# A gather, scan and store pipeline of seven passes: forward turns two groups ahead, scaling three ahead

### What does this kernel compute?

```python
# layer 0 (three times): GCN with edge weights
f = (h.reshape(n, C, D) * norm_out) @ ch_w[l]
agg = segment_sum(f[src] * edge_w, dst)
x = relu(agg * norm_in + ch_b[l])
# layer 1: e = relu((x[dst]-x[src]) @ theta + x[src] @ phi); out = segment_max(e, dst)
# layer 2: attention, 8 heads
# layer 3 (three times): e as in layer 1, agg = segment_max(e, src), batch norm, relu
```

### What does the change do?

`forth` runs with lead 2 instead of 1, and `scale` with lead 3 instead of 2. Since `forth` is listed ahead of `hither`, PE's sequence at step s becomes forth(s+2), hither(s), and ScalarE's scale(s+3), evac(s). The ranks keep lead 1 for `flip` and 0 for `meet`, both behind `hither`.

The source counts' prefix in e0 moves from groups 1, 3, 5 to groups 33, 35, 37. The setup makes two more key rows and stores them to DRAM, where nothing reads them, and an iota column that nothing reads. The histogram scans of e0 read their factor of one from PSUM instead of SBUF. The store loop of SyncE is emitted by `pipelined` with the same order.

```diff
-                    pipelined(NG, SETS, eng, *early, (forth, 1), (hither, 0), *late, flat=flat)
+                    pipelined(NG, SETS, eng, *early, (forth, 2), (hither, 0), *late, flat=flat)
...
-                    scaling = [(scale, 2)] if weighted else []
+                    scaling = [(scale, 3)] if weighted else []
                     pipelined(NG, SETS, eng, *early, *scaling, (evac, 0), *late, flat=flat)
...
-                    if g == 1:
+                    if g == 33:
                         starts(count_src, start_src)
-                    if g == 3:
+                    if g == 35:
                         spread_both(1, count_src, start_src)
-                    if g == 5:
+                    if g == 37:
                         numbers(1, 1)
...
-                        c.inc(eng.tensor_tensor_scan(HIST[0:HI, :, lo], ones[0:HI, 0:1].broadcast_to([HI, ET]),
+                        c.inc(eng.tensor_tensor_scan(HIST[0:HI, :, lo], hd[0:HI, 256:257].broadcast_to([HI, ET]),
...
-                    if g in (1, groups + 2):
-                        eng.wait_ge(summed, 1 if g == 1 else 2)
+                    if g in (33, groups + 2):
+                        eng.wait_ge(wmoved, len(turns))
+                        eng.wait_ge(summed, 1 if g == 33 else 2)
...
+                    c.link(eng.tensor_scalar(key_rows_i, rows_i[:, 0], LO.bit_length() - 1, None, ALU.arith_shift_right))
+                    c.link(eng.tensor_copy(key_rows[:, 0], key_rows_i))
+                    c.link(eng.tensor_scalar(key_rows_i, rows_i[:, 0], LO - 1, None, ALU.bitwise_and))
+                    c.link(eng.tensor_copy(key_rows[:, 1], key_rows_i))
+                    eng.sem_inc(masks, 1)
```

More of the change, by code:

```diff
@@ L209, in build @@
         ident = sb("ident", [P, P])
+        iota_p = sb("iota_p", [P, 1])
         identb = sb("identb", [P, P], BF16)
@@ L246, in build @@
         flag_src = dram("flag_src", [EP, 1])
+        src_keys = dram("src_keys", [2, EP], BF16)
         count_src, start_src = sb("count_src", [HI, LO]), sb("start_src", [HI, LO])
@@ L275, in setup @@
             part = E % P
-            rows_w, zero_w, masks_w, misc = carve(
-                TURNED, ((5 * 4, P), F32), ((4 * ET,), F32), ((2, 4, P), BF16), ((2 * RW + P,), F32))
+            rows_w, zero_w, masks_w, keys_w, misc = carve(
+                TURNED, ((5 * 4, P), F32), ((4 * ET,), F32), ((2, 4, P), BF16), ((2, 4, P), BF16), ((2 * RW + P,), F32))
             rows_i = rows_w[0:CH, 0:8, :].bitcast(I32).rearrange("p (s c) e -> p s c e", s=2)
             rows_f = rows_w[0:CH, 8:20, :].rearrange("p (s c) e -> p s c e", s=3)
-            mask_rows = masks_w[0:CH]
+            mask_rows, key_rows = masks_w[0:CH], keys_w[0:CH]
+            key_rows_i = rows_w[0:CH, 8:12, :].bitcast(I32)
             zero = zero_w
@@ L285, in setup @@
             prev_f = misc[0:CH, RW + D + P // 2 + 4:RW + D + P // 2 + 8]
-            key_tmp, iota_i, fc, ch, fcb, fcb_wide, hot, added, XT, TMP, spread = carve(
+            key_tmp, iota_i, fc, ch, fcb, fcb_wide, hot, added, XT, TMP, spread, iota_pi = carve(
                 WORK, ((2, ET), I32), ((ET,), I32), ((LAYERS * 2, D), F32), ((LAYERS * 2, D), F32), ((LAYERS * 2,), F32),
                 ((LAYERS * 2, P), F32), ((2 * HB * (HI + LO),), BF16), ((HB, LO), F32), ((NODE_UNROLL, D), F32),
-                ((NODE_UNROLL, D), F32), ((P,), F32))
+                ((NODE_UNROLL, D), F32), ((P,), F32), ((1,), I32))
             oh_hi = hot[:, 0:2 * HB * HI].rearrange("p (s a w b) -> p s a w b", s=2, b=2, w=HI)
@@ L313, in _ @@
                     eng.iota(iota_i[:, :], pattern=[[1, ET]], base=0, channel_multiplier=0).then_inc(zeroed, 1)
+                    eng.iota(iota_pi, pattern=[[0, 1]], base=0, channel_multiplier=1).then_inc(zeroed, 1)
                     eng.memset(rows_f[:, 2], 0.0).then_inc(padded, 1)
@@ L318, in _ @@
                     eng.memset(X[:, NT - 1, :], 0.0).then_inc(padded, 1)
-                    eng.wait_ge(zeroed, 3)
+                    eng.wait_ge(zeroed, 4)
                     eng.affine_select(out=ident[:, :], in_=ident[:, :], compare_op=ALU.not_equal, fill=1.0,
@@ L327, in _ @@
                     eng.memset(spread[0:HI, 0:4 * NT], 0.0).then_inc(zeroed, 1)
-                    eng.wait_ge(zeroed, 4)
+                    eng.wait_ge(zeroed, 5)
                     eng.affine_select(out=spread[0:HI, 0:4 * NT], in_=spread[0:HI, 0:4 * NT], compare_op=ALU.not_equal, fill=1.0,
@@ L334, in _ @@
                     eng.memset(low_sent, LOW).then_inc(zeroed, 1)
-                    eng.wait_ge(zeroed, 8)
+                    eng.wait_ge(zeroed, 9)
                     eng.memset(sent[0:1, D + HEADS:RW], LOW).then_inc(zeroed, 1)
@@ L384, in _ @@
                                a["L3_gnn_betas"].rearrange("(o l) d -> o (l d)", o=1), LAYERS * D)
-                    eng.wait_ge(zeroed, 9)
+                    eng.wait_ge(zeroed, 10)
                     eng.dma_start(flag_src.rearrange("(p c) o -> p (c o)", p=P), zero[:, 0:ET]).then_inc(row_stored, 16)
@@ L399, in _ @@
                         eng.dma_start(row[:, 0:EP].rearrange("o (c p e) -> p (o c) e", c=4, e=P), mask_rows[:, k]).then_inc(row_stored, 16)
+                    eng.wait_ge(masks, 4)
+                    for k in range(2):
+                        eng.dma_start(src_keys[k:k + 1, :].rearrange("o (c p e) -> p (o c) e", c=4, e=P), key_rows[:, k]).then_inc(row_stored, 16)
                     for k in range(NT // u):
@@ L404, in _ @@
                     eng.wait_ge(rest_in, 80)
-                    eng.wait_ge(row_stored, 208)
+                    eng.wait_ge(row_stored, 240)
                     eng.wait_ge(stored, NT // u * 16)
@@ L481, in _ @@
                     c = Count(eng, chain)
-                    eng.wait_ge(zeroed, 3)
+                    eng.wait_ge(zeroed, 4)
+                    c.inc(eng.tensor_copy(iota_p[:, :], iota_pi))
                     c.inc(eng.tensor_copy(iota_b[:, :], iota_i[:, 0:P]))
@@ L742, in extras @@
                         c.link(eng.reciprocal(norm_in[:, :], norm_in[:, :]))
+                        c.link(eng.tensor_copy(hd[0:HI, 256:257], ones[0:HI, 0:1]))
                     if groups + 9 <= g < groups + 9 + LO:
                         lo = g - (groups + 9)
-                        c.inc(eng.tensor_tensor_scan(HIST[0:HI, :, lo], ones[0:HI, 0:1].broadcast_to([HI, ET]),
+                        c.inc(eng.tensor_tensor_scan(HIST[0:HI, :, lo], hd[0:HI, 256:257].broadcast_to([HI, ET]),
                                                      HIST[0:HI, :, lo], start_src[:, lo:lo + 1], ALU.mult, ALU.add))
@@ L757, in extras @@
                         last.then_inc(dmade, 1)
-                    if g in (1, groups + 2):
-                        eng.wait_ge(summed, 1 if g == 1 else 2)
+                    if g in (33, groups + 2):
+                        eng.wait_ge(wmoved, len(turns))
+                        eng.wait_ge(summed, 1 if g == 33 else 2)
                         eng.matmul(wp[0:HI, 0:1], before[0:HI, 0:HI], small[:, LO - 1:LO], start=True, stop=True).then_inc(above, 1)
-                    if g in (3, groups + 4):
-                        eng.wait_ge(spread_sem, 1 if g == 3 else 2)
+                    if g in (35, groups + 4):
+                        eng.wait_ge(spread_sem, 1 if g == 35 else 2)
                         for k in range(2):
@@ L1189, in store @@
                         eng.sem_inc(o_free, 1)
[L1191 to L1199, removed]
+                    early, late = beside_on("sync", eng)
+                    pipelined(NG, SETS, eng, *early, (lambda g, q, turn: store(g, q), 0), *late, flat=flat)
                     if "sync_end" in side:
```

### What did one profiled run look like?

The page is one execution under the profiler, slowest core; times in us unless marked ns, Lnnn a source line. Parts: engine busy times, 40 slices in busy tenths (PEclk is TensorE's granted clock), DMA queues, the critical chain, the costliest instruction groups (busy, mean ns, idle before and its releaser), DMA issues. The chain is left out here.

```text
span 5601.6 us, 78920 instructions
## 1 busy us (share of the span) xinstructions
PE 3522.5 (63%) x18564; PEld 2837.5 (51%) x18564; DVE 3331.8 (59%) x7488; ACT 1870.9 (33%) x4237; POOL 3320.6 (59%) x3471
## 2 busy tenths in 40 slices
PE   6665667777777776676655666165556555565652
PEld 5655556555556655554443344155544455454551
DVE  6986545554455555899947777644444444444444
ACT  3555445444345544222223333132221222122221
POOL 4777555554455554477646666347762777537771
PEclk8787767777777778899957777577777777778675
DMA  3888556665466662588728998258871888448881
GB/s 111 243 239 230 161 161 173 175 172 153 128 172 174 174 174 82 160 234 233 219 74 236 244 249 240 69 157 236 237 222 58 228 236 237 138 134 236 237 236 55
DMA packets 951880, 1026.09 MB, mean 183 GB/s; under 512 B 299639, under 2 KB 830385, under 8 KB 951769
## 3 DMA queue, kind: packets, MB, share of 16 engines
q1 hardware_dynamic: 788584, 581.90, 35.0%
q0 software_dynamic: 163184, 442.91, 30.3%
HBM read 573.05 MB, written 449.15 MB: 182 GB/s over the span
## 5 line engine op out<-in xcount | busy, mean ns | idle before, releaser
L1209 POOL DMA_INDIRECT WORK<-table,idxbuf x2744 | 2615.1, 953 | 1627.1 <-issue 763.3
L1254 DVE TENSOR_TENSOR_SCAN WORK<-maskbuf,WORK,e_fm 128x512 f32<-128x512 bf16 x1372 | 1680.8, 1267 | 941.6 <-PE e_fm L1224 931.0
L1224 PE MATMUL e_fm<-ident,WORK 128*128 128x128 f32 x5488 | 1021.8, 347 | 1023.9 <-DMA WORK<-table,idxbuf 796.3
L1278 ACT ACTIVATE WORK<-e_em 128x512 f32<-128x512 f32 x1372 | 769.8, 590 | 2150.8 <-PE e_em L1233 2117.2
L1224 PEld LDWEIGHTS e_fm<-ident,WORK 128*128 128x128 f32 x5488 | 818.3, 180 | 1184.3 <-DMA WORK<-table,idxbuf 784.5
L1233 PE MATMUL e_em<-ident,WORK 128*128 128x128 f32 x5488 | 1064.4, 359 | 374.3 <-DVE WORK L1254 367.4
L1233 PEld LDWEIGHTS e_em<-ident,WORK 128*128 128x128 f32 x5488 | 939.7, 194 | 413.7 <-issue 363.2
L1271 ACT ACTIVATE WORK<-WORK,wbuf 128x256 f32<-128x256 f32 x1176 | 498.2, 494 | 293.9 <-DMA WORK<-table,idxbuf 293.9
L1606 POOL DMA_INDIRECT WORK<-table_attention,idxbuf x392 | 378.5, 966 | 183.1 <-issue 111.5
L830 DVE SCALAR_TENSOR_TENSOR ARENA<-e_rb,upto 128x128 bf16<-128x128 f32 x392 | 90.6, 287 | 625.4 <-PE e_ra L859 625.4
L1636 PE MATMUL att_o<-WORK 128*128 128x264 f32 x784 | 296.5, 543 | 0.0
(11 more groups left out here) (306 smaller groups left out, 4642.5 us busy)
## 6 DMA issues: line engine op xcount, KB each, us to landing
edge_results<-WORK SPq DMA_DIRECT2D x686, 512.0 KB, 3.8
edge_results_attention<-WORK SPq DMA_DIRECT2D x98, 544.0 KB
WORK<-table,idxbuf POOLq DMA_INDIRECT x2744
maskbuf<-nst_dst SPq DMA_DIRECT2D x294, 128.0 KB, 4.1
maskbuf<-low_src SPq DMA_DIRECT2D x294, 128.0 KB, 4.7
ARENA<-dst_row SPq DMA_DIRECT2D x98, 256.0 KB
table<-ARENA SPq DMA_DIRECT2D x35, 640.0 KB, 3.2
maskbuf<-low_dst SPq DMA_DIRECT2D x98, 128.0 KB
```

The source lines that it names most:

```text
L1209: eng.indirect_dma_start(G[:, q * GT + k, 0:D], None, T, bass.IndirectOffsetOnAxis(ap=idxbuf[:, q, k:k + 1], axis=0)).then_inc(got[q].sem, 16)
L1224: last = eng.transpose(fm[:, q % 2, h, k * P:(k + 1) * P], G[:, q * GT + k, h * P:(h + 1) * P], ident[:, :])
L1254: last = eng.tensor_tensor_scan(S[:, q % 2, h, :], maskbuf[:, q, :], fm[:, q % 2, h, :], S[:, 1 - q % 2, h, GT * P - 1:GT * P], op0, op1)
L1278: eng.activation(O[:, q % 2, 2 * pair:2 * pair + 2, 0:D], em[:, pair], ACT.Copy).then_inc(pairs, 1)
```

### What were the times without the change?

| | |
|---|---|
| median of 3 runs | 5608.33 us |
| profiled execution, its time / its span | 5603.36 us / 5601.6 us |
| PE / DVE / ACT / POOL busy | 63% / 59% / 33% / 59% |
| mean granted TensorE clock | 0.756 |
| gathers, 2744 | 953 ns each |
| scans, 1372 of 128x512 | 1267 ns each |

### What was predicted before the run?

The prediction took a VectorE and TensorE ring to bound e1 and e2, GpSimd's gathers e0, and VectorE e3. It summed 5608 + 140 + 45 + 2 to about 5795 us, range 5715 to 5860.

### Faster or slower?

Run time went up by 2.4%.

The changed kernel takes 5740.54 us, the median of 8 runs (5732.29 to 5755.09), against 5607.22 us for the kernel before, measured beside it (8 runs). The ratio is 1.024, 95% interval 1.0229 to 1.0251: it is slower by 2.4%, about 133 us. The profiled execution took 5728.38 us, its span is 5726.6 us, 125.0 us more than before.

What follows compares the result with a forecast made beforehand.

Steps and rivals of the forecast that it cites:

- The step on that pass: Pass e0: evacuation and prefetch wait for a gather three groups on, 16.7 us against 15, about 0.5 us a group, +45 us.
- the sum: Whole kernel: 5608 + 140 (rank passes) + 45 (e0) + 2, about 5795 us.
- The step on the rank passes: Passes e1 and e2: the VectorE and TensorE ring, about 13.7 us for two groups, gains one forward turn, +140 us.
- The unweighted passes: Passes e5 to e7 keep slack for one more period: 0; e3 is set by VectorE: 0 to -5 us.
- a term that was far too large: Passes e1 and e2: one more forward turn in the ring of each pair, +140 us.
- two that were too small: Pass e0: prefetch waiting for a later gather, +45 us; passes e5 to e7: slack remains, 0, with e3 0 to -5.
- its two causes: Forward turn added to the ring in e1 and e2, +140 us; evacuation waiting for a later gather in e0, +45 us.

Runs made afterwards that it cites:

- e0: A pass of the kernel, not a run: weighted, node counts beside; gathers span 507.3 us before, 589.8 in the changed kernel.
- e1: A pass of the kernel, not a run: weighted, ranks beside; gathers span 652.2 us before, 659.8 in the changed kernel.
- e2: A pass of the kernel, not a run: weighted, ranks beside; gathers span 652.9 us before, 658.6 in the changed kernel.
- e3: A pass of the kernel, not a run: unweighted, order beside; gathers span 493.8 us before, 497.3 in the changed kernel.
- e5: A pass of the kernel, not a run: unweighted; gathers span 488.6 us before, 492.6 in the changed kernel.
- e7: A pass of the kernel, not a run: unweighted; gathers span 488.7 us before, 495.2 in the changed kernel.
- e6: A pass of the kernel, not a run: unweighted; gathers span 488.6 us before, 493.3 in the changed kernel.

### Why the range held though its terms were wrong

**The main cause.** Most of the loss comes from ScalarE's order with scaling three groups ahead, in the first weighted pass, e0. Each step s emits the scaling of group s+3 and then the evacuation of group s, so the evacuation of a group, its store and the fetch of indices, masks and weights for the group six further on stand behind a gather issued three groups later. That chain takes 18.3 us on average for three groups where the gathers' issue takes 15, and GpSimd waits for the weights' fetch: 116.8 us in this pass behind its first gathers, against 19.8 in the kernel before. Scaling three ahead, put into the kernel before by itself, lengthened the pass from 507.3 to 596.8 us and the kernel to 1.019 of before (5723.11 us); with the evacuation listed ahead of that same scaling, the pass took 508.1 us and the kernel 1.0019 of before. The whole change measured 1.024, with 589.8 us in that pass: of its 133 us, the scaling by itself makes 104. The other 30 go to the forward turn two ahead and the rest of the diff (the moved counts' prefix, the setup's extra rows), which were not separated.

**The step on that pass** named this chain but was mis-sized: 16.7 us against three periods, +45 us in all; measured +82.5. In the 33 chains of the changed kernel at whose end GpSimd waited more than 1 us, the mean is 18.31 us. The gather landed 3.71 us after its last issue (2.82 to 6.83), where 2 had been taken from the start of a pass; even in the kernel before the median in this pass was 2.62. The landing of the weights, with the start of the next gather, took 4.51 for 4. The other terms were near or too large: issue 4.70 for 5.0, scaling 1.61 for 1.7, evacuation 1.06 for 1.05, store and fetches 2.72 for 3. What makes gathers land later in mid-pass no run varied. Two smaller slips stand in the sum: 1.7 us over three groups is 0.57 a group and was written as 0.5, and the pass took 5.23 us a group before (507.3 over 97), not the 5.0 of the issue. It takes 6.08 now.

**The step on the rank passes** (e1 and e2, where each pair of groups also computes the edges' ranks) failed, and it was the largest term: +140 us were forecast for e1 and e2, and they lost 7.6 and 5.7, at the start of the pass and for the most part by the scaling. The reasoning was that the ring of a pair (VectorE's places and scan, then TensorE's turns, then places again) takes in a second forward turn, since a forward turn two ahead must wait for the scan that just ends. It does, but the sum priced that turn and left every other TensorE duration as it was, and they weren't: in the pairs shown here the granted clock fell to half in TensorE's idle stretch or at its end, and rose again while TensorE worked. Stretches of pass e1 in the kernel before (idle, backward turn, flips, forward turn, backward turn, meet):

```profile
1022.20:1025.70 3.50, 0.00 (x0) 0.00 (x0) 3.26 (x8) 0.00 (x0) 2.84 (x3) 0.95 0.62 155
1025.70:1027.30 1.60, 1.57 (x8) 1.58 (x9) 1.60 (x3) 0.43 (x1) 1.03 (x2) 0.50 0.29 85
1027.30:1029.40 2.10, 2.10 (x10) 1.06 (x8) 1.35 (x2) 0.77 (x2) 1.79 (x2) 0.50 0.42 123
1029.40:1031.00 1.60, 1.60 (x9) 1.58 (x9) 0.00 (x0) 1.47 (x4) 0.99 (x3) 0.50 0.88 271
1031.00:1032.40 1.40, 1.40 (x9) 1.40 (x8) 0.00 (x0) 1.40 (x5) 0.91 (x1) 0.57 0.87 219
```

and of the changed kernel (idle, forward, backward, flips, forward, backward):

```profile
1016.70:1021.10 4.40, 0.03 (x1) 0.00 (x0) 4.11 (x14) 1.76 (x5) 1.65 (x2) 0.70 0.80 192
1021.10:1022.80 1.70, 1.62 (x8) 1.65 (x9) 1.70 (x4) 0.00 (x0) 1.19 (x2) 0.50 0.52 152
1022.80:1024.40 1.60, 1.60 (x9) 1.60 (x8) 1.25 (x2) 0.39 (x1) 1.20 (x2) 0.50 0.28 82
1024.40:1026.20 1.80, 1.80 (x10) 0.99 (x9) 0.00 (x0) 0.80 (x2) 1.50 (x2) 0.75 0.48 130
1026.20:1027.00 0.80, 0.80 (x8) 0.79 (x8) 0.00 (x0) 0.69 (x2) 0.49 (x2) 1.00 0.54 187
1027.00:1027.90 0.90, 0.90 (x10) 0.90 (x9) 0.00 (x0) 0.90 (x3) 0.60 (x2) 1.00 0.98 273
```

A part of the idle stretch alone, in the kernel before and then in the changed one:

```profile
1022.20:1025.30 3.10, 0.00 (x0) 0.00 (x0) 2.86 (x7) 0.00 (x0) 2.48 (x3) 1.00 0.63 151
```

```profile
1018.50:1021.10 2.60, 0.00 (x0) 0.00 (x0) 2.54 (x4) 1.44 (x4) 1.65 (x2) 0.50 0.88 180
```

A row gives the stretch, its length, the busy time (and instructions) of TensorE, its weight loads, VectorE, ScalarE and GpSimd, and then the granted clock, the DMA share and GB/s. Over many pairs (1020 to 1180 us) the mean granted clock is 0.75 in both kernels, so the share of half clock is the same; what differs is where it falls. In the changed kernel 2.6 us of it pass while TensorE stands idle, where it costs nothing. Before, the half clock (0.50, the 1.2 GHz level) covers the backward turn, the flips and the forward turn, and most of the last backward turn. After, it ends during the flips, and the last two turns take 0.80 and 0.90 us instead of 1.60 and 1.40. From the scan's end to the end of meet, the last products of a pair on TensorE, both kernels need 9.2 us (1025.7 to 1034.9, and 1021.2 to 1030.4), with one forward turn more in the second, and a pair takes 13.66 us in both. With the idle stretch filled by unused transposes, pairs in which the clock stayed at its full level took 10.82 us in the kernel before and 11.77 in the changed one: the forward turn is in the ring, at 0.95 us, and the clock had hidden it.

The Trainium skill, page "TensorE: Matmul & The Clock Gate", section "HAM oscillation — how this bites in real kernels", tells of a kernel whose TensorE starts every tile at the low clock because it waits for data between tiles. These traces agree: 0.50 granted to the first turns after the idle stretch in both kernels, 1.00 over 420 us of pass e1 with the stretches of the kernel before filled.

**The unweighted passes** were forecast at 0 (e3 at 0 to -5) and lost 3.5 to 6.5 us each, 18.7 in all, though in e5 to e7 the gathers still set the pace. Three other kernels with the same order in e5 to e7 lost 7.5 to 12.0 us a pass there, so the size is not the same in every execution. The scan now waits for an evacuation behind the forward turn, the fetches come a period later, and GpSimd, whose idle time between gathers was 0.30 us throughout, shows stray waits of up to 1.9 us. With scaling alone three ahead these passes stayed within 1.2 us, and with forward turns alone two ahead they lost 1.0 (e3) and 7.7 to 9.8 us, so this part belongs to the forward turn. That the later fetches are what makes GpSimd wait there is read from the order and was not tested.

**The total.** 5795 us was forecast and 5740.54 measured. Direction and range held by luck in good part: a term that was far too large (140 for 13) and two that were too small (45 for 82.5, none for 18.7) partly made up for each other. The sum was not right, and of its two causes only the smaller one was real. Also, the two leads were priced as if they were independent. Forward turns alone two ahead took 1.1136 of the kernel before, because a forward turn then waits for a scaling that stands behind an evacuation (172.7 us of such waits in e1, against 19.3); the third lead of scaling takes that wait away. A ring through two engines' orders has to be looked for with both leads as they are.

### What carries over to other kernels?

In a software pipeline whose engines run in order, a larger lead for one step makes every step listed behind it wait for the later group's data. Follow the buffer's loop (issue, landing, the steps in front, evacuation, store, fetch, landing) and divide it by the sets that remain after the lead: here some 18.3 us over three groups instead of four turned slack into the limit, and the order of two entries in a list gave it back. When TensorE has an idle stretch in a ring, don't add durations of one clock level: read the granted clock by stretch, since moving the stretch moves which work runs slow, and consider filling it: in the kernel before that gave 277 us back.

### What did the hardware show that was not expected?

- 26 idle-time transposes for every second group, with results unused, took the kernel before from 5617.47 to 5340.76 us (one run): the rank pair fell from 13.66 to 10.82 us, with the granted clock in that pass going from 0.75 to 1.00.
- The rank pair takes 13.66 us in both kernels, to 0.01 us, though the order and the durations on TensorE differ. Between its 13th and 37th pair, e1 has a mean of 13.65 us a pair in four kernels: before, changed, and the two with scaling alone three ahead. The stretches show how the clock makes up for the added turn. That the ring falls into step with the clock's changes would explain the equality, but no run varied it, and it is left open.
- In e0 of the changed kernel gathers landed 3.71 us after their last issue on average in the 33 chains that held GpSimd up, and at the start of pass e6 2.0 us, before any store of the pass was under way.
